# Attention and recurrence on eight cores: the exponentials of queries 128-255 turned by VectorE and DMA instead of TensorE

## The diff under test

`far_exponentials` now writes the exponentials of queries 128-255 into a buffer of their own, `far_rows`, with the query on the partition. VectorE turns each 32x32 block of half a batch in one `transpose` (`turn_far`, 8 of 128x1024 elements) into the buffer of the batch before, which has been read by then. The blocks are then in the right orientation but on the wrong partitions; 64 DMAs of 32 partitions x 2 KB (64 KB each, 4.2 MB in all), issued on SyncE's queue, move them within SBUF into `probs_exp`. That tile is now laid out by the four groups of 32 queries; group q is overwritten with queries 128+32q onwards once the values of its first 32 queries are made: groups 0 and 1 after tile 1, groups 2 and 3 after tile 3. TensorE's 1024 turning matmuls and the sixteen copies of VectorE are gone. A step that had them now has one clock-keeping matmul of 192, 160 or 240 columns. The stores of the output share the queue of SyncE with the moves. The clock-keeping matmul's unread result goes to another bank of PSUM than before.

```diff
@@ -91,7 +91,8 @@
         neg_max = sb("neg_max", [P, B, NG, P])
         neg_maxT = sb("neg_maxT", [P, B, NG, P], F32R)
         neg_far = sb("neg_far", [P, B, NH])
-        probs_exp = sb("probs_exp", [P, B, NH, NC, T])
+        probs_exp = sb("probs_exp", [P, NJ, B, NH, NC, TO])
+        far_rows = sb("far_rows", [P, B + 1, NH, NC, P])
 
 
         resid = sb("resid", [P, NK, H])
@@ -120,10 +121,8 @@
         out_bank = [unit[1][:, 2 * i, :] for i in range(2)]
         program_bank = unit[1][:, 2, 0:B]
         mod_bank = unit[1][:, 0]
-        far_bank = [u[:, i:i + 2].rearrange("p a t -> p (a t)").rearrange("p (b c t) -> p b c t", b=B, c=NC)
-                    for u, i in ((unit[0], 2), (unit[2], 0))]
         shift_bank = flat0[S:P, T + S:T + S + 1]
-        clock_bank = unit[0][P - HD:P, 0:2].rearrange("p a b -> p (a b)")
+        clock_bank = unit[2][P - HD:P, 0:2].rearrange("p a b -> p (a b)")
 
 
         consts_pool = sem("consts_pool")
@@ -173,7 +172,7 @@
         logit_psum = sems("logit_psum", 2)
         near_exp = sems("near_exp", 2)
         far_turned = sem("far_turned")
-        far_done = sem("far_done")
+        far_moved = sems("far_moved", NJ)
         program_psum = sem("program_psum")
         program_done = sem("program_done")
         mod_psum = sem("mod_psum")
@@ -260,14 +259,13 @@
                     "turned": turned_done}[what][n] if what != "setup" else wu_done
 
 
-        far_steps = [9, 10, 13, 18, 19, 20, 21, 22, 23, 24, 25, 32, 33, 34, 35, 40, 45, 46, 47, 48, 49, 50, 51, 52,
-                     55, 58, 59, 60, 61, 62, 64, 69, 74, 75, 76, 77, 78, 79, 80, 81, 84, 85, 88, 89, 90, 91, 92, 93,
-                     94, 95, 96, 101, 106, 107, 108, 109, 110, 111, 112, 113, 116, 117, 120, 121]
-
-        def tile_columns(k):
-
-            at = TO * (k - NJ) if NJ <= k < NJ + NJ // 2 else TO * k
-            return slice(at, at + TO)
+        def far_blocks(b):
+
+            return far_rows[:, b - 1 if b else B].rearrange("p s c t -> p (s c t)").rearrange("p (a n) -> p a n", a=NJ)
+
+        def region(k):
+
+            return k % NJ
 
         last_parts = [(slice(0, H // 2), out_bank[(NK - 1) % 2][:, 0:H // 2]), (slice(H // 2, H), turn_bank[:, 0])]
 
@@ -295,10 +293,28 @@
             for b in range(B):
                 sp.dma_start(resid[TO * b:TO * b + TO], x[b].rearrange("(k t) h -> t k h", t=TO)).then_inc(resid_in, 16)
 
-            for k in range(NK):
-
+            def move_far(q, b):
+                for a in range(NJ):
+                    sp.dma_start(probs_exp[TO * a:TO * a + TO, q, b].rearrange("p s c t -> p (s c t)"),
+                                 far_blocks(b)[TO * q:TO * q + TO, a]).then_inc(far_moved[q], 16)
+
+            def store(k):
                 sp.wait_ge(out_done, k + 1 + (k == NK - 1))
                 sp.dma_start(out[:, TO * k:TO * k + TO], out_sb[:, k % 2]).then_inc(stored[k % 2], 16)
+
+            sp.wait_ge(later_psum, B)
+            for b in range(B):
+                sp.wait_ge(far_turned, 2 * b + 2)
+                for q in range(2):
+                    move_far(q, b)
+                if b == 1:
+                    store(0)
+            sp.wait_ge(later_psum, B * (NJ - 1))
+            for q in range(2, NJ):
+                for b in range(B):
+                    move_far(q, b)
+            for k in range(1, NK):
+                store(k)
             for n in range(2):
                 sp.wait_ge(stored[n], 16 * (NK // 2))
 
@@ -428,8 +444,9 @@
             def exponentials(b, u):
 
                 act.wait_ge(logit_psum[u], 2 * nth("logits", b))
-                act.activation(probs_exp[:, b, 2 * NG * u:2 * NG * u + 2 * NG, :, 0:P].rearrange("p s c t -> p (s c) t"),
-                               unit_of("logits", b, u)[:].rearrange("p s (c t) -> p (s c) t", t=P),
+                slots = slice(2 * NG * u, 2 * NG * u + 2 * NG)
+                act.activation(probs_exp[:, :, b, slots].rearrange("p k s c t -> p (s c) k t"),
+                               unit_of("logits", b, u)[:].rearrange("p s (c k t) -> p (s c) k t", c=NC, k=NJ),
                                ACT.Exp).then_inc(near_exp[u], 1)
 
             def far_exponentials(b, u):
@@ -437,8 +454,7 @@
                 act.wait_ge(far_max[u], nth("far", b))
                 for i in range(2 * NG):
                     s = 2 * NG * u + i
-                    last = act.activation(probs_exp[:, b, s, :, P:T], unit_of("far", b, u)[:, i].rearrange("p (c t) -> p c t", t=P),
-                                          ACT.Exp, bias=neg_far[:, b, s:s + 1])
+                    last = act.activation(far_rows[:, b, s].rearrange("p c t -> p (c t)"), unit_of("far", b, u)[:, i], ACT.Exp, bias=neg_far[:, b, s:s + 1])
                 last.then_inc(far_exp[u], 1)
 
             context(0)
@@ -631,12 +647,14 @@
                 dve.tensor_scalar(yu[S:P, k].rearrange("p b t -> p (b t)"), u_bank, bu[S:P, :], None, ALU.add)\
                     .then_inc(u_done, 1)
 
-            def keep_far(n):
-
-                half, h = divmod(n, NH)
-                at = (0, P + S)[half]
-                dve.wait_ge(far_turned, B * NJ * (n + 1))
-                dve.tensor_copy(probs_exp[:, :, slot(h), :, at:at + S], far_bank[n % 2]).then_inc(far_done, 1)
+            def turn_far(b, u):
+
+                dve.wait_ge(far_exp[u], nth("far", b))
+                if b and u == 0:
+                    dve.wait_ge(far_turned, 2 * b)
+                slots = slice(2 * NG * u, 2 * NG * u + 2 * NG)
+                blocks = far_blocks(b).rearrange("p a (s t) -> p s a t", t=TO)[:, 2 * NG * NC * u:2 * NG * NC * u + 2 * NG * NC]
+                dve.transpose(blocks, far_rows[:, b, slots].rearrange("p s c (a t) -> p (s c) a t", a=NJ)).then_inc(far_turned, 1)
 
             def keep_program():
                 dve.wait_ge(program_psum, B)
@@ -700,52 +718,30 @@
             make_input(0)
 
             divide(1)
+            turn_far(0, 0)
             keep_turned(1)
+            turn_far(0, 1)
             row_sums(1)
-            keep_far(0)
             norm_rows(1)
             keep_program()
-            keep_far(1)
+            turn_far(1, 0)
             keep_norm_turned(1)
             make_input(1)
+            turn_far(1, 1)
             keep_mod()
-            keep_far(2)
             divide(2)
             output(0)
             keep_turned(2)
-            keep_far(3)
+            turn_far(2, 0)
             row_sums(2)
             norm_rows(2)
-            keep_far(4)
-            keep_far(5)
+            turn_far(2, 1)
+            turn_far(3, 0)
             keep_norm_turned(2)
             make_input(2)
-            keep_far(6)
+            turn_far(3, 1)
             divide(3)
-            output(1)
-            keep_turned(3)
-            keep_far(7)
-            row_sums(3)
-            norm_rows(3)
-            keep_far(8)
-            keep_far(9)
-            keep_norm_turned(3)
-            make_input(3)
-            keep_far(10)
-            keep_far(11)
-            divide(4)
-            output(2)
-            keep_turned(4)
-            keep_far(12)
-            row_sums(4)
-            norm_rows(4)
-            keep_far(13)
-            keep_far(14)
-            keep_norm_turned(4)
-            make_input(4)
-            keep_far(15)
-            divide(5)
-            for k in range(5, NK):
+            for k in range(3, NK):
                 output(k - 2)
                 keep_turned(k)
                 row_sums(k)
@@ -899,14 +895,14 @@
                     for j in (2 * u, 2 * u + 1):
                         h = NJ * g + j
                         for c in range(NC):
-                            last = pe.matmul(values_v[TO * b:TO * b + TO, h], probs_exp[:, b, slot(h), c, 0:TO],
+                            last = pe.matmul(values_v[TO * b:TO * b + TO, h], probs_exp[:, 0, b, slot(h), c],
                                              v_aug[:, b, c, h], start=(c == 0), stop=(c == NC - 1), tile_position=(0, TO * b))
                 if u == 1:
                     last.then_inc(o_psum, 1)
 
             def values(k, b, h, c):
 
-                prod = pe.matmul(values_v[TO * b:TO * b + TO, h], probs_exp[:, b, slot(h), c, tile_columns(k)],
+                prod = pe.matmul(values_v[TO * b:TO * b + TO, h], probs_exp[:, region(k), b, slot(h), c],
                                  v_aug[:, b, c, h], start=(c == 0), stop=(c == NC - 1), tile_position=(0, TO * b))
                 if h == NH - 1 and c == NC - 1:
                     prod.then_inc(later_psum, 1)
@@ -921,8 +917,8 @@
 
                 if n == 0:
                     pe.wait_ge(later_o_done, k - 1)
-                if k in (NJ, NJ + 2) and n % NC == 0:
-                    pe.wait_ge(far_done, NH * ((k - NJ) // 2) + n // NC + 1)
+                    if k >= NJ:
+                        pe.wait_ge(far_moved[k - NJ], 16 * NJ * B)
                 for b in range(B):
                     values(k, b, n // NC, n % NC)
 
@@ -1079,22 +1075,6 @@
```

(60 more changed lines are left out.)

## The computation

```python
x = _layernorm(builder_state, g1, beta1)          # 32 x 256 x 256
base_n = _layernorm(base_state, g1, beta1)
scores = einsum('bhqd,bhkd->bhqk', q, k) / sqrt(HD)   # 8 heads of 32
attn = softmax(scores, axis=-1)
x = residual + einsum('bhqk,bhkd->bhqd', attn, v) @ W_o.T + b_o
residual = x
U = (_layernorm(x, g2, beta2) @ W_in.T + b_in) @ Bmat   # 64 wide
def step(s, u_t):
    s = silu(s @ A.T) + u_t
    return (s, s)
states = scan(step, 0, U)                          # 256 steps in time
out = residual + states @ Cmat + (program_probs.mean(axis=1) @ W_prog.T + b_prog)
```

## Baseline

| | |
|---|---|
| three runs, median | 216.92 us (216.64 to 217.08) |
| the profiled execution | 215.57 us; span of its slowest core 213.8 us |
| spans of the cores | 210.9 to 213.8 us |
| mean granted TensorE clock of the cores, as a share of full speed | 0.970 to 1.000 |
| PE / PEld busy | 191.5 us (90%) / 130.2 us (61%), 4644 instructions each |
| VectorE busy | 80.8 us (38%), 204 instructions |
| ScalarE busy | 77.2 us (36%), 325 instructions |
| GpSimd busy | 36.5 us (17%), 45 instructions |
| DMA of data, of instructions | 5.87 MB, 0.59 MB |

### Profiler output for the unedited kernel

How to read it: one execution, slowest core, us unless ns; L and a number is a source line. 1 busy time by engine, 2 the same in 40 slices (tenths; PEclk the granted TensorE clock), 3 DMA queues, 4 the chain that set the end, 5 groups by cost and what they waited for, 6 DMA issues and landing times.

```text
span 213.8 us, 10030 instructions; the slowest of 8 cores (210.9 to 213.8 us)
## 1 busy us (share of the span) xinstructions
PE 191.5 (90%) x4644; PEld 130.2 (61%) x4644; DVE 80.8 (38%) x204; ACT 77.2 (36%) x325; POOL 36.5 (17%) x45
## 2 busy tenths in 40 slices
PE   7598999999986987997998679799999999999992
PEld 7476788778954675765676567556556556433331
DVE  0797959650582151452353135331321321310000
ACT  2044565356574322232232223233333333333330
POOL 3279996000000010220002001100200200200000
PEclk9969999999999999999999999999999999999998
DMA  4999400000000000000000001000000000000000
GB/s 122 271 309 212 91 0 3 0 5 3 3 0 3 3 6 3 10 24 3 6 28 6 5 6 29 3 6 28 3 3 28 3 3 27 3 5 24 3 0 25
DMA packets 5769, 7.03 MB, mean 33 GB/s; under 512 B 480, under 2 KB 5216, under 8 KB 5728
## 3 DMA queue, kind: packets, MB, share of 16 engines
q1 hardware_dynamic: 5312, 5.87, 10.5%
q10 hardware_dynamic: 416, 0.52, 1.0%
HBM read 5.35 MB, written 1.05 MB: 30 GB/s over the span
## 4 chain that ended last, share of the span: by engine, by line
PE 82%; issue 7%; DVE 5%; DMA 2%; ACT 1%; POOL 1%; SPq 0%; DVEq 0%; ACTq 0%
PE unit L963 23%; PE unit L1215 14%; PE unit L1092 7%; PE bank L909 6%; PE bank L976 4%; PE unit L841 4%; PE unit L1000 4%; PE bank L816 3%; PE bank L806 3%; PE bank L826 3%; DMA vecs<-in_vectors 2%; PE unit L863 2%; PE bank L956 2%; PE bank L902 2%; PE unit L1013 2%
## 5 line engine op out<-in xcount | busy, mean ns | idle before, releaser
L963 PE MATMUL unit<-packed 128*32 128x96 f32 (+3 forms) x386 | 80.4, 304 | 0.0
L479 ACT ACTIVATE yu<-unit 64x4 f32<-64x4 f32 x255 | 43.7, 171 | 99.5 <-PE unit L1215 99.5
L1215 PEld LDWEIGHTS unit<-yu,packed 128*32 128x32 f32 x1020 | 37.5, 108 | 50.2 <-ACT yu L479 34.7
L1215 PE MATMUL unit<-yu,packed 128*32 128x4 f32 x1020 | 59.7, 183 | 2.5 <-issue 1.4
L909 PE MATMUL bank<-v_aug,probs_exp 128*32 128x33 f32 x896 | 32.7, 202 | 3.0 <-issue 3.0
L963 PEld LDWEIGHTS unit<-packed 128*32 128x32 f32 x386 | 33.6, 110 | 1.2 <-issue 1.2
L1092 PE MATMUL unit<-ident,probs_exp 128*32 128x64 f32 x1024 | 28.6, 220 | 4.1 <-issue 3.7
L350 POOL TENSOR_TENSOR rstd<-rstd,minus_half 128x1 f32<-128x1 f32 x8 | 4.4, 552 | 128.7 <-DVE rstd L617 128.7
L909 PEld LDWEIGHTS bank<-v_aug,probs_exp 128*32 128x32 f32 x896 | 20.6, 110 | 3.6 <-issue 3.5
L1092 PEld LDWEIGHTS unit<-ident,probs_exp 128*32 128x32 f32 x1024 | 19.5, 110 | 5.0 <-issue 4.5
L639 DVE COPY probs_exp<-unit 128x512 f32<-128x512 f32 x16 | 11.0, 689 | 13.9 <-PE unit L1092 13.8
(11 more groups left out here) (111 smaller groups left out, 224.2 us busy)
## 6 DMA issues: line engine op xcount, KB each, us to landing
c_in<-in_ctx SPq DMA_DIRECT2D x4, 256.0 KB, 8.4
resid<-in_x SPq DMA_DIRECT2D x4, 256.0 KB, 10.4
out<-out_sb SPq DMA_DIRECT2D x8, 128.0 KB
x_in<-in_x SPq DMA_DIRECT2D x3, 256.0 KB, 8.9
packed<-in_pack SPq DMA_DIRECT2D x1, 736.0 KB, 10.8
wkv<-in_wkvT SPq DMA_DIRECT2D x1, 512.0 KB, 7.5
x_in<-in_x ACTq DMA_DIRECT2D x1, 256.0 KB, 5.4
wq<-in_wqT ACTq DMA_DIRECT2D x1, 256.0 KB, 6.1
```

What stands on the lines that cost most here:

```text
L479: act.activation(yu[0:S, t // TO, :, t % TO], z_bank, ACT.Silu).then_inc(y_ready, 1)
L963: pe.matmul(clock_bank[:, 0:columns], aT2[:, 0:HD], woT[:, 0, 0:columns], start=True, stop=True, tile_position=(0, P - HD))
L1215: z = pe.matmul(z_bank[HD * i:HD * i + HD], aT2[:, HD * i:HD * i + HD], yu[:, (t - 1) // TO, :, (t - 1) % TO], start=True, stop=True, tile ...
```

## Timing with the edit

Change in run time: -5.9%.

The kernel takes 204.28 us (median) after the change and 216.78 us before it in the same job; the ratio is 0.9405, with a 95% interval of 0.9354 to 0.9455. It is 12.5 us faster. Of the four executions after, three took 203.71 to 204.66 us, and the fourth, at 213.47 us with granted clocks of 0.84 to 0.91 on the cores of one die, counts in the median but not in the ratio.

The account below looks back on a forecast made before the run. The prediction took the recurrence as the bound where the change acts, with stalls in its first half. It summed 216.9 - 13.5 (stalls removed) + 1.3 (given back) = 204.7 us, range 202.8 to 209.5.

Parts of the forecast that it names:

- the floor of the first: First half of the recurrence: at the second half's 0.502 us per step it would last 63.75 us.
- 13.5 us of stalls: First half of the recurrence: stalls beside or because of the turning, to go with the change, 13.5 us at most.
- That the stalls were the supply of instructions: TensorE, first half: supply of short, dense instructions (1024 turning products with as many weight loads) seems to fall behind.
- two signs: TensorE stands still inside a run of identical matmuls, and "issue" ends idle time ahead of turning and value products.
- 6.7 us in 8 gaps: TensorE ahead of the turning and the value products: 3.7 + 3.0 us idle ended by "issue", gaps up to 1.3 us.
- What the change adds, put at 1.3 us: Time given back out of the 13.5 us for added transpositions and moves, in part off the path: 1.3 us.
- A transposition: VectorE: one of eight new 128x1024 transpositions, estimated at 1.2 to 2 us; sixteen copies of 0.69 us go.
- The tightest place: Second tile: two transpositions stand ahead of the copy of the turned norm, 0 to 1.5 us of new wait.
- A few issue gaps: The 64 moves carry 4.2 MB while the instruction queue loads 0.59 MB; that may leave a few gaps.
- The way to slower, 219 us: Moves crowd instruction loads, stalls stay and values of query 128 wait for late pieces: 219 us; chance of slower 0.04.

## Review

### Why the prediction was right

The forecast was 204.7 us, within 202.8 to 209.5; the kernel takes 204.28 us, from 216.78 us.

**The main cause.** The kernel before lost 11.2 to 13.5 us per core, 11.9 us in the mean, in the first half of its recurrence because TensorE's instructions did not arrive fast enough where a step held eight turning matmuls (sixteen records of the profile) beside its other work. The change takes these matmuls off TensorE, and the first half, which took 74.96 to 77.27 us by core, takes 63.74 to 63.87 us, the pace of the second half. Two runs show it from both sides. With half of the turning matmuls taken out of the kernel before, and all of VectorE's copies, semaphores and turning steps kept, the stalls fell to 0.7 us in the mean and the kernel took 204.59 us. With eight matmuls of 4 columns that nothing reads put into 64 steps of the kernel after, stalls of 18.6 us came and it took 223.86 us. With four instead of eight, it was 4.7 us. What counts is how many instructions the steps have, beyond a threshold, not how much they compute. The granted clock is no rival: it was 1.00 in both halves of the recurrence on the slowest core before and on that after.

**The size of the gain, read from two halves.** The forecast took the 0.502 us per step of the second half as the floor of the first, so 77.27 - 63.75 = 13.5 us of stalls. The slowest core after has a first half of 63.78 us, so between those two this is what went, to 0.1 us. The other seven cores had only 11.2 to 12.4 us to lose. A single core's trace overstated the term for the kernel as a whole; the slowest core of an execution was that one partly because it stalled most. After the change the last core is another, whose recurrence began at 70.15 us in place of 67.56 us, so the profiled executions differ by 13.5 - 2.6 = 10.9 us in span. That the medians differ by 12.5 us, 0.3 us from the forecast's 12.2, is in part luck.

**That the stalls were the supply of instructions.** The forecast said it as "seems", on two signs, gaps inside a run of identical matmuls and the releaser "issue". It called the 6.7 us in 8 gaps that it showed most of the 13.5 us; they are half. The same view, waits of TensorE in the kernel before from 66 to 210 us, has five more such gaps, 9.7 us in all:

```profile
PE unit L1215 <- issue: 1.4, 2, 1.0
PE bank L976 <- issue: 1.2, 2, 0.9
PE bank L956 <- issue: 0.4, 1, 0.4
```

The runs above show the supply as the cause, and the trace of the kernel before shows where the gaps stand. Three in a row from TensorE's timeline, and what TensorE started between their ends (us, busy us and records of matmuls, then of weight loads):

```profile
114.90 0.19 PE L909 MATMUL bank<-v_aug,probs_exp 128*32 128x33 f32 x1 [0.95 <-issue]
118.90 0.22 PE L1092 MATMUL unit<-ident,probs_exp 128*32 128x64 f32 x1 [1.09 <-issue]
122.63 0.26 PE L1092 MATMUL unit<-ident,probs_exp 128*32 128x64 f32 x3 [0.59 <-issue]
```

```profile
114.90:118.90 4.00, 2.83 (x128) 2.16 (x128) 1.11 (x2) 0.86 (x5) 0.00 (x0) 1.00 0.01 4
118.90:122.62 3.72, 3.14 (x128) 2.34 (x128) 1.05 (x2) 1.03 (x6) 0.00 (x0) 1.00 0.03 7
```

From gap to gap it is 256 records each time. That holds for all 98 "issue" gaps in front of a matmul in the first half on the eight cores: the distances of neighbouring gaps are multiples of 256 records, to within 4, whatever the matmul ahead of which they stand, and each ends 1.2 to 1.6 us after a 16 KB packet of the instruction queue has landed, never two gaps after one packet. So TensorE stood at the ends of blocks of instructions and waited for the next block. The Trainium skill, page "Runtime: NRT & Kernel Launch", section "Instruction fetch mechanics", says that an engine's instruction memory is refilled in blocks of 16 KiB, 256 instructions, by a DMA queue of its own. The trace agrees: 0.59 MB in 36 packets is 16.4 KB each, and the gaps are 256 records apart. The same section calls the cost of crossing a block mostly hidden; that holds here with 12 to 30 records per 0.50 us step (no "issue" gap in the second half of any run) and does not hold in a row of steps with 56, where a block costs up to 1.5 us of visible wait.

**What the change adds, put at 1.3 us.** The total came out near, the places were wrong. A transposition was put at 1.2 to 2 us and takes 1.24 us. The tightest place was said to be the second tile, where two transpositions stand ahead of the copy of the turned norm, with up to 1.5 us of new wait. There is none, by little. VectorE's timeline after, in that place, and TensorE's first product that reads the copy:

```profile
94.45 2.59 DVE L657 STREAM_TRANSPOSE far_rows<-far_rows 128x1024 f32<-128x1024 f32 x2
97.13 0.42 DVE L642 COPY xn2T<-bank 128x256 f32<-128x256 f32 x1
```

```profile
97.61 0.41 PE L952 MATMUL bank<-xn2T,wu 128*32 128x128 f32 x4
```

The copy ends at 97.55 us, and the product starts at 97.61 us, with no wait on record. "A few issue gaps" from the moves' traffic did not come either, on any core. What came was not foreseen: the store of the second tile's output stands behind 32 moves in SyncE's queue, and on three of eight cores VectorE waits 3.9 to 4.0 us for it before it may write that buffer again, and TensorE stands for 1.1 to 1.3 us at step 134. With that store issued ahead of the moves this gap was gone on all cores, and the kernel took 204.24 us, no measurable difference: the core that ended last had not had the gap. Thus the term of 13.5 us was too large for most cores, and the 1.3 us were paid by some cores, in another place, and not by the last one. Term by term the forecast is worse than its total.

**The way to slower, 219 us.** It was that the moves crowd the instruction loads. An effect shows only with a TensorE short of instructions, and it is small: with eight small matmuls more in 64 steps, the stalls were 18.6 us with the moves and 15.8 us without them and the waits for them (one run each, on two chips, so the 2.8 us are an indication). In the kernel after, the 4.2 MB of moves run beside steps of mostly 28 records and cost no gap with the releaser "issue" on any core.

### What to carry to other kernels

Where an engine stands inside a run of like instructions with the releaser "issue", count the instructions from gap to gap and look at the packets of the instruction queue; if the gaps stand a fixed count apart, then fewer instructions, not less work, is the remedy, and taking out half of the excess may give nearly all of the gain. But fewer, larger instructions must fit into the gap that they fill: two 128-wide products in place of eight 32-wide ones removed the same stalls and made each turning step 0.34 us longer, and the kernel took 228.15 us. When bulk DMAs join a queue, check which small store stands behind them and who waits for its buffer.

### What the hardware showed that was not expected

- The supply of instructions has a rate, and a sharp edge. Where two gaps are one block of 256 records apart, they are 3.6 us apart in the mean (3.3 to 4.0 us, kernel before, eight cores); my estimate from that is 35 to 36 matmul and weight-load records per step of 0.502 us. The first half has 41 per step in the mean before the change (stalls of 11.9 us) and 33 with half of the turning (0.7 us). With four small matmuls more in 64 steps of the kernel after it has 35 (4.7 us), with eight 43 (18.6 us), both with the moves beside.
- SBUF-to-SBUF moves (67 to 101 GB/s over the core's DMA queues from 81 to 137 us of the kernel after) seem to slow it a little more: 2.8 us of 18.6 us, from one run each on two chips.
- A 128x1024 fp32 transposition in 32x32 blocks takes 1.24 us on VectorE, 0.21 us more than ScalarE's exponential of that size. The Trainium skill, page "VectorE: DVE Perf Modes", section "The three transpose paths", says that it turns 32x32 blocks only; the kernel after agrees, since it needs 64 moves to bring the blocks to their partitions, each 2.4 us (median) from issue to landing.
